# Early loads reordered and cut in smaller pieces, first projections by channel half, attention contexts of a head pair in shared columns

### Which function is being tuned?

```python
# x: (32, 64, 256), context: (32, 64, 256), float32
# layer 0, 16 heads of 16 channels
h = layernorm(x);            q, k, v = split(h @ w_qkv + b_qkv)
x = x + merge(softmax(mask(q k^T / 4)) v) @ w_ao + b_ao
h = layernorm(x);            q = h @ w_q + b_q;  k, v = split(context @ w_kv + b_kv)
x = x + merge(softmax(mask(q k^T / 4)) v) @ w_co + b_co
x = x + gelu_tanh(layernorm(x) @ w1 + b1) @ w2 + b2
# layer 1, 16 heads of 128 channels, twice (own weights each), then an MLP
for i in (1, 2):
    q = layernorm(x) @ wq_i + bq_i;  k = context @ wk_i + bk_i;  v = context @ wv_i + bv_i
    k, v = append(k, bias_k_i), append(v, bias_v_i)      # one more key per head
    x = x + softmax(q k^T / sqrt(128)) v @ wo_i + bo_i
x = x + gelu(layernorm(x) @ w_fc1 + b_fc1) @ w_fc2 + b_fc2
```

### Which lines change?

- The constants become two loads on the load queue: the early columns before the first weight unit, the rest after unit 3. The identity of 64 (ident2) and the half mask are gone.
- Value-bias chunks cover 2 head pairs instead of 4, in 4 buffers instead of 2. GpSimd prepares the value-bias rows after the first normalisation's statistics, not VectorE after the first keys.
- The bias rows come in three loads: 2, 2 and 4 rows; the last goes after unit 11.
- K0 and Q0 are steps of one channel half each (K0 0, Q0 0, K0 1, Q0 1), the quads go by token tile first, and both first units are split before the step "turn".
- The contexts of a head pair, one in partitions 0 to 63 and one in 64 to 127, share columns; ctx0 is for a token tile and takes two transposes where it took four products for a channel half. The output weights' rows are reordered to suit.

```diff
-BV_CHUNK = 4
-
-
-COLS, n_cols = {}, 0
+BV_CHUNK = 2
+BV_SLOTS = 4
...
+CONSTS = ("ident", "group", "parity")
+EARLY_SMALL = SMALL["ln1_s"][0]
+
+
+ROW_PARTS = ((0, 2), (2, 4), (4, 8))
...
-    s = norm_steps(0) + [("set_up",), ("K0", SELF), ("Q0", SELF), ("bias_rows",), ("mask",), ("bias_keys",)]
+    s = norm_steps(0) + [("set_up",)] + [(kind, SELF, p) for p in range(KD) for kind in ("K0", "Q0")] + [("mask",), ("bias_keys",)]
     s += narrow_steps(SELF)
-    s += norm_steps(1) + [("Q0", CROSS)]
+    s += norm_steps(1) + [("Q0", CROSS, p) for p in range(KD)]
...
-    ("z", 0): 1, ("K0", SELF): 2, ("E0", SELF, 0): 2, ("E0", SELF, 1): 1, ("T0", SELF, 1): 1, ("O0", SELF, 1): 1, ("T0", SELF, 3): 1,
+    ("turn", 0): 2, ("K0", SELF, 0): 1, ("E0", SELF, 0): 2, ("E0", SELF, 1): 1, ("T0", SELF, 1): 1, ("O0", SELF, 1): 1, ("T0", SELF, 3): 1,
...
             def load_bias_rows(chunk):
 
-                if chunk >= 2:
-
-                    sp.wait_ge(dve_took.sem, dve_took.after(("V", (chunk - 1) * BV_CHUNK - 1)))
+                if chunk >= BV_SLOTS:
+
+                    sp.wait_ge(dve_took.sem, dve_took.after(("V", (chunk - BV_SLOTS + 1) * BV_CHUNK - 1)))
                 n = BV_CHUNK * 2 * HD1
-                sp.dma_start(bv_rel[chunk % 2][:, :], dram["bv_scratch"][chunk * n:(chunk + 1) * n].partition_broadcast(P))\
-                    .then_inc(bv_rel_loaded[chunk % 2], DMA)
+                sp.dma_start(bv_rel[chunk % BV_SLOTS][:, :], dram["bv_scratch"][chunk * n:(chunk + 1) * n].partition_broadcast(P))\
+                    .then_inc(bv_rel_loaded[chunk % BV_SLOTS], DMA)
+
+            def load_rows(part):
+                first, end = ROW_PARTS[part]
+                sp.dma_start(rows[:, first:end, :], dram["rows"][:, first:end, :]).then_inc(rows_loaded[part], DMA)
 
             sp.dma_start(x[:, :, :], dram["x"].rearrange("(t p) d -> p t d", p=P)).then_inc(x_loaded, DMA)
+            sp.dma_start(small[:, 0:EARLY_SMALL], dram["small"][:, 0:EARLY_SMALL]).then_inc(small_loaded, DMA)
             load_unit(0)
             load_unit(1)
+            sp.dma_start(bv_raw[:, :, :], dram["bv_xv"]).then_inc(bv_loaded, DMA)
+            sp.dma_start(c_raw[:, :, :], dram["cT"].rearrange("(k p) t -> p k t", p=P)).then_inc(c_loaded, DMA)
             load_unit(2)
-            sp.dma_start(c_raw[:, :, :], dram["cT"].rearrange("(k p) t -> p k t", p=P)).then_inc(c_loaded, DMA)
             sp.dma_start(masks[:, :], dram["masks"]).then_inc(masks_loaded, DMA)
             load_unit(3)
-            sp.dma_start(rows[:, 0:FIRST_ROWS, :], dram["rows"][:, 0:FIRST_ROWS, :]).then_inc(first_rows_loaded, DMA)
+            load_rows(0)
+            sp.dma_start(small[:, EARLY_SMALL:], dram["small"][:, EARLY_SMALL:]).then_inc(late_small_loaded, DMA)
+            sp.wait_ge(bv_ready, 1)
+            sp.dma_start(dram["bv_scratch"].rearrange("(h n) -> h n", n=HD1), bv_raw[:, 0, :]).then_inc(bv_stored, DMA)
             load_unit(4)
-            sp.wait_ge(set_up.sem, set_up.after("bv"))
-            sp.dma_start(dram["bv_scratch"].rearrange("(h n) -> h n", n=HD1), bv_raw[:, 0, :]).then_inc(bv_stored, DMA)
-            load_unit(5)
             sp.wait_ge(bv_stored, DMA)
             load_bias_rows(0)
+            load_unit(5)
             load_unit(6)
-            sp.dma_start(rows[:, FIRST_ROWS:, :], dram["rows"][:, FIRST_ROWS:, :]).then_inc(rows_loaded, DMA)
+            load_bias_rows(1)
             load_unit(7)
-            load_bias_rows(1)
-            chunk = 2
-            for n in range(8, len(UNITS)):
+            load_rows(1)
+            load_unit(8)
+            load_unit(9)
+            load_unit(10)
+            load_bias_rows(2)
+            load_unit(11)
+            load_rows(2)
+            load_bias_rows(3)
+            chunk = 4
+            for n in range(12, len(UNITS)):
                 load_unit(n)
                 if chunk < LAYERS * PAIRS // BV_CHUNK and UNITS[n] == ("kv", chunk * BV_CHUNK - 1):
                     load_bias_rows(chunk)
...
+                    if key[0] == 0:
+                        pool.wait_ge(bv_loaded, DMA)
+                        pool.tensor_tensor(bv_raw[:, 0, :], bv_raw[:, 0, :], bv_raw[:, 1, :], ALU.subtract).then_inc(bv_ready, 1)
...
-            act.dma_start(small[:, :], dram["small"]).then_inc(small_loaded, DMA)
-            act.dma_start(bv_raw[:, :, :], dram["bv_xv"]).then_inc(bv_loaded, DMA)
...
-                if kind == "bias_rows":
-                    dve.wait_ge(bv_loaded, DMA)
-                    dve.tensor_tensor(bv_raw[:, 0, :], bv_raw[:, 0, :], bv_raw[:, 1, :], ALU.subtract).then_inc(set_up.sem, 1)
...
                 elif kind == "bias_keys":
+                    dve.wait_ge(late_small_loaded, DMA)
                     dve.tensor_tensor(bk_rel[:, :], col("bk1", 0, LAYERS * NH), col("xk1", 0, LAYERS * NH), ALU.subtract).then_inc(set_up.sem, 1)
...
-                    part, t = divmod(j, NT)
-                    to = heads[:, part, 2 * t:2 * t + 2, :].rearrange("p b (i e n) -> p (b i) e n", e=2, n=HD0)
+                    t, part = divmod(j, KD)
                     for half in range(2):
-                        last = dve.scalar_tensor_tensor(to[:, :, half, :], o[:, :, half * HD0:(half + 1) * HD0], const("half")[:, half:half + 1],
-                                                        total0[:, :].unsqueeze(2).to_broadcast([P, 2 * B, HD0]), ALU.mult, ALU.mult)
+                        own = slice(half * SEQ, (half + 1) * SEQ)
+                        to = heads[own, 2 * t:2 * t + 2, part * SEQ:(part + 1) * SEQ].rearrange("p b (i n) -> p b i n", n=HD0)
+                        last = dve.tensor_tensor(to, o[own, :, half * HD0:(half + 1) * HD0].rearrange("p (b i) n -> p b i n", b=2),
+                                                 total0[own, :].rearrange("p (b i) -> p b i", b=2).unsqueeze(3).to_broadcast([SEQ, 2, HEAD_GROUPS, HD0]),
+                                                 ALU.mult)
                     last.then_inc(heads_done.sem, 1)
...
                 elif kind == "ctx0":
                     dve.wait_ge(ctx_hi.sem, ctx_hi.after(st))
-                    dve.tensor_tensor(ctxT[0][1][:, key[1], :], filled(st)[:, 0:T], ctxT[0][0][:, key[1], :].bitcast(F32), ALU.subtract)\
+                    dve.tensor_tensor(turned(ctxT[0][1], key[1]), by_head(filled(st)), turned(ctxT[0][0], key[1]).bitcast(F32), ALU.subtract)\
                         .then_inc(ctx_lo.sem, 1)
...
-                    if j % NT == 0:
-
-                        pe.wait_ge(act_took.sem, act_took.after(("Q0", w, j // NT)))
-                        pe.wait_ge(dve_took.sem, dve_took.after(("K0", w, j // NT)))
+                    t, part = divmod(j, KD)
+                    if t == 0:
+
+                        pe.wait_ge(act_took.sem, act_took.after(("Q0", w, part)))
+                        pe.wait_ge(dve_took.sem, dve_took.after(("K0", w, part)))
...
-                    w, p = key
-                    pe.wait_ge(heads_done.sem, heads_done.after(("O0", w, (p + 1) * NT - 1)))
-                    for b in range(B):
-                        last = pe.matmul(filled(st)[:, b * SEQ:(b + 1) * SEQ], heads[:, p, b, :], const("ident2"), start=True, stop=True)
+                    w, t = key
+                    pe.wait_ge(heads_done.sem, heads_done.after(("O0", w, (t + 1) * KD - 1)))
+                    for b in range(2):
+                        last = pe.transpose(filled(st)[:, b * P:(b + 1) * P], heads[:, 2 * t + b, :], const("ident"))
                     last.then_inc(full.sem, 1)
...
-                                            late=0, ready=lambda h, j: ((ctx_hi, ctx_lo)[h].sem, (ctx_hi, ctx_lo)[h].after(("ctx0", w, j))))
+                                            late=0, ready=lambda h, j: ((ctx_hi, ctx_lo)[h].sem, (ctx_hi, ctx_lo)[h].after(("ctx0", w, t))))
...
+    def by_parity(weight):
+
+        return weight.reshape(NH // 2, 2, HD0, D).transpose(1, 0, 2, 3).reshape(D, D)
```

More of the change, by code:

```diff
@@ L61 @@
 FILL_BANKS = 3
-BV_CHUNK = 4
-COLS, n_cols = {}, 0
+BV_CHUNK = 2
+BV_SLOTS = 4
+SMALL, n_small = {}, 0
 for _name, _n in (
-    ("ln0_s", KD), ("ln0_b", KD), ("ln1_s", KD), ("ln1_b", KD), ("ln2_s", KD), ("ln2_b", KD),
+    ("ident", P), ("group", HEAD_GROUPS), ("parity", 2), ("ln0_s", KD), ("ln0_b", KD),
+    ("bq01", KD), ("bq02", KD), ("bk01", KD), ("bk02", KD),
+    ("ln1_s", KD), ("ln1_b", KD), ("ln2_s", KD), ("ln2_b", KD),
     ("ln3_s", KD), ("ln3_b", KD), ("ln4_s", KD), ("ln4_b", KD), ("ln5_s", KD), ("ln5_b", KD),
-    ("bq01", KD), ("bq02", KD), ("bk01", KD), ("bk02", KD), ("b10", NF), ("b11", NF),
+    ("b10", NF), ("b11", NF),
     ("bq1", LAYERS * NH), ("bk1", LAYERS * NH), ("xk1", LAYERS * NH), ("xv1", LAYERS * NH),
 ):
[L72 to L82, removed]
+    SMALL[_name] = (n_small, _n)
+    n_small += _n
+CONSTS = ("ident", "group", "parity")
+EARLY_SMALL = SMALL["ln1_s"][0]
+ROW_PARTS = ((0, 2), (2, 4), (4, 8))
 ROWS = ("bv01", "bo01", "bv02", "bo02", "b02", "bo11", "bo12", "b12")
```

(98 more changed lines are left out.)

12 lines of the change are left out of this document (6 added, 6 removed).

### Where does the old version spend its time?

The page is one execution under the profiler, slowest core; times in us unless marked ns, Lnnn a source line. Parts: engine busy times, 40 slices in busy tenths (PEclk is TensorE's granted clock), DMA queues, the critical chain, the costliest instruction groups (busy, mean ns, idle before and its releaser), DMA issues.

```text
span 219.2 us, 4363 instructions; the slowest of 8 cores (216.6 to 219.2 us)
## 1 busy us (share of the span) xinstructions
PE 198.1 (90%) x1701; PEld 186.1 (85%) x1701; DVE 144.1 (66%) x328; ACT 135.7 (62%) x271; POOL 103.7 (47%) x61
## 2 busy tenths in 40 slices
PE   2598965999998989999999999999999999988994
PEld 2487965998978988998899999997999999887993
DVE  2498973665989677999447565538477565646681
ACT  2266675326676827946768787787537988650830
POOL 2167647930440584399206554458930348216400
PEclk9999999699999999999999999999999999999999
DMA  5978999300962234665701425025571141000001
GB/s 124 231 242 155 231 295 297 132 0 1 220 259 99 99 112 175 203 207 194 258 7 61 136 96 186 22 84 191 147 223 58 57 132 64 0 3 0 1 3 48
DMA packets 8581, 27.70 MB, mean 126 GB/s; under 512 B 944, under 2 KB 2032, under 8 KB 8560
## 3 DMA queue, kind: packets, MB, share of 16 engines
q1 hardware_dynamic: 8368, 27.18, 40.1%
q10 hardware_dynamic: 192, 0.23, 0.4%
HBM read 27.13 MB, written 0.28 MB: 125 GB/s over the span
## 4 chain that ended last, share of the span: by engine, by line
PE 61%; DMA 10%; DVE 9%; ACT 8%; POOL 5%; issue 3%; SPq 2%; DVEq 0%; ACTq 0%
PE fill L256 29%; PE acc L256 14%; DMA stage<-in_w_units 9%; PE C L987 7%; POOL ring_lo L475 4%; PE S L966 4%; ACT ring_hi L520 3%; DVE z L660 2%; PE PT L976 2%; DVE acc L790 1%; PE C L916 1%; PE fill L862 1%; DVE stats L622 1%; POOL rstd L485 1%; PE fill L924 1%
## 5 line engine op out<-in xcount | busy, mean ns | idle before, releaser
L475 POOL TENSOR_TENSOR ring_lo<-stage,ring_hi 128x1024 fp32r<-128x1024 f32 x38 | 92.1, 2439 | 94.6 <-ACT ring_hi L520 94.6
L520 ACT ACTIVATE ring_hi<-stage 128x1024 fp32r<-128x1024 f32 (+1 forms) x45 | 45.8, 1041 | 9.3 <-DMA stage<-in_w_units 9.2
L256 PE MATMUL fill<-hT_hi,ring_hi 128*128 128x256 f32 x108 | 32.9, 308 | 0.6 <-issue 0.3
L256 PE MATMUL fill<-hT_hi,ring_lo 128*128 128x256 f32 x108 | 30.8, 289 | 0.0
L256 PE MATMUL fill<-hT_lo,ring_hi 128*128 128x256 f32 x108 | 28.9, 290 | 0.0
L771 DVE SCALAR_TENSOR_TENSOR ctxT_lo<-C,small_sb,ctxT_hi 128x256 fp32r<-128x256 f32 x32 | 14.0, 479 | 19.0 <-ACT ctxT_hi L594 19.0
L256 PEld LDWEIGHTS fill<-hT_hi,ring_hi 128*128 128x128 f32 x108 | 21.2, 196 | 2.6 <-issue 0.8
L573 ACT ACTIVATE kT_early<-fill,bk_rel 128x256 f32<-128x256 f32 x28 | 11.8, 473 | 18.1 <-PE fill L256 18.1
L256 PE MATMUL fill<-c_hi,ring_hi 128*128 128x256 f32 x68 | 20.7, 305 | 1.3 <-issue 0.9
L256 PEld LDWEIGHTS fill<-hT_hi,ring_lo 128*128 128x128 f32 x108 | 21.4, 198 | 0.0
L256 PEld LDWEIGHTS fill<-hT_lo,ring_hi 128*128 128x128 f32 x108 | 20.3, 198 | 0.2
(11 more groups left out here) (106 smaller groups left out, 484.6 us busy)
## 6 DMA issues: line engine op xcount, KB each, us to landing
stage<-in_w_units SPq DMA_DIRECT2D x43, 512.0 KB, 4.6
bv_rel<-bv_scratch SPq DMA_DIRECT2D x4, 512.0 KB, 7.3
rows_sb<-in_rows SPq DMA_DIRECT2D x1, 768.0 KB, 12.5
stage<-in_w_units SPq DMA_DIRECT2D x2, 256.0 KB, 6.8
x_sb<-in_x SPq DMA_DIRECT2D x1, 256.0 KB, 3.6
heads<-in_cT SPq DMA_DIRECT2D x1, 256.0 KB, 9.5
rows_sb<-in_rows SPq DMA_DIRECT2D x1, 256.0 KB, 10.1
out<-x_sb SPq DMA_DIRECT2D x2, 128.0 KB, 1.8
```

The costliest lines, as they stand in the source:

```text
L256: done = pe.matmul(out, weights(a, part), moving(b, part), start=(first and n == 0), stop=(last and n == len(products) - 1))
L475: pool.tensor_tensor(lo[:, 0:n_w], raw(key[0])[:, 0:n_w], hi[:, 0:n_w].bitcast(F32), ALU.subtract).then_inc(unit_lo[False].sem, 1)
L520: act.activation(unit(u)[0][:, 0:n_w], raw(u)[:, 0:n_w], ACT.Copy).then_inc(unit_hi.sem, 1)
```

### How fast was the old version?

| | |
|---|---|
| time, median of 3 runs | 221.68 us (221.51 to 223.23) |
| the profiled execution | 221.08 us, span of its slowest core 219.2 us |
| TensorE (PE) busy over the span | 198.1 us, 90% |
| VectorE (DVE), ScalarE (ACT), GpSimd (POOL) busy | 144.1, 135.7, 103.7 us |
| chain that ended last | PE 61%, DMA 10%, DVE 9%, ACT 8%, POOL 5% |
| loads of rows_sb | 256.0 KB (10.1 us to landing) and 768.0 KB (12.5 us) |
| loads of bv_rel | 512.0 KB each, four of them |
| four 128x128 transposes into PT (core 3, at 30.63 us) | 0.66 us |

### Did it help?

Run time went down by 1.4%.

The changed kernel took 218.55 us (median of 4 runs, 217.80 to 219.11) against 221.59 us for the kernel before on the same chip. The ratio is 0.9856, with a 95% interval of 0.981 to 0.9902: 3.0 us faster, by the medians. The prediction was 215.4 us with a range of 212.6 to 219.2.

The account below looks back on a forecast made before the run. The prediction took the load queue to set the pace where the change acts first. Its terms, 2.6 + 1.5 + 1.5 + 0.7 = 6.3 us off 221.68, gave 215.4 us, range 212.6 to 219.2.

Parts of the forecast that it names:

- these bytes delay the late units: Load queue: about 1 MB stands ahead of the late weight units; at 281 GB/s that is 3.7 us, above the 2.43 us wait.
- The low clock: TensorE on core 0, 35 to 40 us, at clock 0.50: expected to go, bringing core 0 to core 7's level, 2.6 us.
- shorter waits: Waits for weight units that core 7 too has: about 1.5 us of them expected to go.
- The earlier start: Start of the kernel: earlier normalisation and first query half start the score chain perhaps 0.7 us sooner.
- The contexts: Four context steps on TensorE: two transposes for four products, 1.06 us to about 0.33 each; 1.5 us counted as realised.
- The way to the other side: Load queue stands until value-bias store lands; unit 5 later, every core at low clock: about 224.0 us; slower by over 1%: 0.04.

### Why was the prediction right in direction and twice too large?

**Main cause.** The change is faster because about 1 MB of value-bias and bias rows no longer goes ahead of the weight units that the self attention waits for (units 6 to 8, counted from 0). With the changed loads alone the kernel took 219.04 us against 221.34 us (ratio 0.9874), nearly all of the whole change's 0.9856. With the same loads, but the value-bias chunks and the late rows in their old sizes and nearly their old places, it took 221.00 us against 221.29 us (0.9986). On core 3 of that kernel ScalarE waited 2.20 us for unit 8 and the span was 218.9 us; on core 2, where it came in time, the span was 214.0 us. The prediction's step that these bytes delay the late units, and that moving them brings the units in time, held. What the runs add is that the rest of the changed loads, the early constants and the new order at the start, had its own share in the median core: without the trim it still ended 1.9 us earlier than before (averages over the executions), and the slowest core 0.3 us. Whether the trim would do without them was not measured.

**The low clock was to go on all cores, and did not.** The prediction took 2.6 us from it, the difference between core 0 (clock 0.974) and core 7 (1.000), and 1.5 us more from shorter waits: 4.1 us for the loads. The loads alone gave 2.3 us by the medians (2.8 us by the ratio of 0.9874). The mechanism was right on seven cores of the profiled execution, which ran at full clock and ended by 215.1 us. But the time is that of the slowest core, and core 0 waited 1.78 us for unit 8, ran from 35 to 40 us at a granted clock of 0.72, that is, in part at 1.2 instead of 2.4 GHz, and ended at 217.1 us. The other three executions had two such cores each, at 216.6 to 217.1 us. The median core gained 3.45 us and the slowest 2.1. The step that failed is to let the slowest core reach the level of the best one. Nor was the difference of 2.6 us the clock's alone: in the same execution of the kernel before, core 3 ended at 219.2 us like core 0, at a mean clock of 0.992, after a wait of 2.43 us for unit 8. On core 0 the clock fell to 0.51 from 30 to 35 us and 0.50 from 35 to 40 us, after a stretch at full clock in which TensorE was busy 3.31 of 5 us. ScalarE waited 1.84 us for a weight unit in that stretch and 2.35 us for the one after it. The Trainium skill, in "TensorE: Matmul & The Clock Gate", section "HAM oscillation — how this bites in real kernels", describes matmuls that start at the low clock again after waits for DMA. The trace agrees, with these numbers of core 0.

**In the whole change the low clock stayed.** In the profiled execution all cores were at 0.974 to 0.992, and core 0 had a new stretch of 0.66 at 10 to 15 us. Over the executions of each kernel, cores with a mean clock of 0.998 or more were 12 of 152 before and ended at 216.7 us on average; with the changed loads alone they were 25 of 32, at 214.6 us; in the whole change 2 of 32, at 214.9 and 215.0 us. Sixteen transposes more, placed where TensorE waits, made it 12 of 24, at 213.8 us (without the execution of 236.94 us), and the time 217.62 us (0.9808). So the low clock hides about 1 us of the missing gain; the intervals of the two ratios overlap, and the figure is no better than that.

**The earlier start, counted with 0.7 us, brought nothing.** With the halves of keys and queries and the early splits alone, the kernel took 221.62 us against 221.34 us (0.9997). The last step of the normalisation started 1.9 us sooner, and ScalarE then waited on half of the cores for the second weight unit (1.34 us on core 3), which now stands ahead of the turned input in its order. That wait follows from the new order of the steps and was left out of the sum. In the whole change the start did come sooner: the first scores were masked at 15.98 us, against 17.18 before and 17.19 in the changed kernel with the halves taken back. But at the first residual addition nothing of it was left (42.05 against 41.87 us with them taken back).

**The contexts, counted with 1.5 us, brought 1.0 us** (0.9948 alone). A context step, which turns the contexts of the heads for the output projection, fell from 1.06 to 0.41 us (0.33 was forecast), 2.6 us in four steps. Nothing of it shows at the first residual addition, and 0.6 us shows at the second. The self attention still waited for units: ScalarE of every core waited 1.42 to 2.69 us for unit 8. That this wait hid the saving is argued, not shown.

**The terms were too large; whether they add up is open.** By the medians the three parts alone gave 2.3, -0.3 and 1.0 us, together 3.0 us, where the prediction had 4.1, 0.7 and 1.5 us, and the whole change gave 3.0 us. By the ratios, 0.9874, 0.9997 and 0.9948, the product is 0.982 where the whole change measured 0.9856. But with the loads and the contexts changed and without the halves the kernel took 219.19 us (0.9905), no better than with the loads alone (219.04 us), so on top of the loads the contexts brought nothing to the time. Cores at a mean clock of 0.998 or more did end 0.6 us earlier with the contexts added (214.0 against 214.6 us), but they were 15 of 32 instead of 25. The intervals are 0.3 to 0.7% wide either way, so part of this may be noise. Why fewer cores then keep the full clock stays open.

**The way to the other side was half real.** The forecast's rival was that the value-bias store, issued behind megabytes of loads, would hold the queue, delay unit 5 and cost every core the low clock, for about 224.0 us. It did hold the queue: it stood 7.2 us instead of 0.6, and ScalarE waited 2.18 us for unit 5 on core 3, where it had not before. But the store is also issued 7 us earlier, so on core 0 the queue went on at 15.87 us, about as before (16.30), and unit 5 was issued 1.0 us later than before (16.24 against 15.27 us). The low clock did come at 10 to 15 us on five cores (0.66 to 0.69), before unit 5 was due, and the kernel was still 3.0 us faster.

### What carries over to other kernels?

When one load queue feeds the critical weights, count the bytes that stand ahead of each unit that is waited for, and move or split whatever is needed later; here putting 1 MB back cost 2.0 us of 219, about 1%. With several cores the slowest one sets the time, and a wait that is gone on seven of eight cores can still set it through the eighth: look at every core's clock and span, and forecast the slowest. Terms of a sum that lie in the same stretch of waits need not add up: here the contexts brought 1.0 us by themselves and nothing on top of the loads.

### What did the runs show of the hardware?

A wait can cost more than it lasts. With the value-bias chunks and late rows back in their old sizes, a core that waited 2.20 us for a unit, and then ran at a granted clock of 0.71 from 40 to 45 us, ended at 218.9 us, and one that did not wait at 214.0, a difference of 4.9 us. A third core of that execution waited 2.55 and 1.74 us for two units, kept the full clock and ended at 216.4. These are three cores of one execution, so the share of the clock in the 4.9 us is not measured apart. And a small store is not fast behind a full queue: 16 KB landed 1.4 us after its issue on core 3 before, and 8.1 us after it in the changed kernel, where it was issued at 7.62 us behind loads of 2.7 MB (the sum of their sizes), about half of them still under way (an estimate, from 133 and 286 GB/s in the first two windows of 5 us).
